# Where a routing scatter starts in a two-block transformer kernel: spread over the second attention, or after its last exponential

**Profiler page.** The page is one execution under the profiler, slowest core; times in us unless marked ns, Lnnn a source line. Parts: engine busy times, 40 slices in busy tenths (PEclk is TensorE's granted clock), DMA queues, the critical chain, the costliest instruction groups (busy, mean ns, idle before and its releaser), DMA issues.

```text
span 795.3 us, 14818 instructions
## 1 busy us (share of the span) xinstructions
PE 587.6 (74%) x4230; PEld 397.9 (50%) x4231; DVE 490.5 (62%) x1456; ACT 323.1 (41%) x790; POOL 230.0 (29%) x326
## 2 busy tenths in 40 slices
PE   5994698998878893799775776444699999999300
PEld 2652464654765552677653554222476666666200
DVE  4657576880588753367673365536576666666668
ACT  2440465767465540455542445120044343343200
POOL 2440000004111250000024344364035555555500
PEclk9995889999988996799986678665899999999755
DMA  6879938000000289120201411462134444444193
GB/s 205 222 249 229 216 105 259 4 2 3 1 1 1 80 253 244 41 93 11 102 29 61 158 58 62 161 250 94 32 104 121 128 124 126 125 122 129 63 410 110
DMA packets 49822, 95.20 MB, mean 120 GB/s; under 512 B 8612, under 2 KB 40556, under 8 KB 48108
## 3 DMA queue, kind: packets, MB, share of 16 engines
q1 hardware_dynamic: 41196, 71.21, 31.1%
q0 software_dynamic: 7424, 19.15, 6.8%
q10 hardware_dynamic: 1152, 4.19, 1.3%
HBM read 58.54 MB, written 35.59 MB: 118 GB/s over the span
## 4 chain that ended last, share of the span: by engine, by line
PE 51%; DVE 23%; issue 7%; DMA 5%; ACT 5%; SPq 3%; another core or an unknown queue 3%; POOL 2%; ACTq 0%; DVEq 0%; POOLq 0%
PE banks L1411 9%; PE banks L1426 7%; PE banks L1203 6%; DVE arena L1978 4%; PE banks L1036 4%; DMA arena<-negT 4%; PE banks L1159 4%; PE banks L1224 3%; DVE mx L1706 3%; PE banks L1420 2%; PE banks L1398 2%; PE banks L1042 2%; PE banks L1206 2%; PE banks L1104 2%
## 5 line engine op out<-in xcount | busy, mean ns | idle before, releaser
L924 ACT ACTIVATE arena<-banks 128x512 f32<-128x512 f32 (+1 forms) x256 | 131.0, 547 | 149.5 <-PE banks L1206 74.9
L1203 PE MATMUL banks<-arena 98*128 98x256 bf16 (+1 forms) x512 | 99.7, 281 | 59.5 <-DMA arena<-negT 30.3
L1709 DVE TENSOR_REDUCE mx<-banks 128x4 f32<-128x1024 f32 (+1 forms) x48 | 58.2, 1223 | 66.1 <-PE banks L1163 42.6
L1203 PEld LDWEIGHTS banks<-arena 98*128 98x128 bf16 x512 | 49.3, 106 | 95.5 <-DMA arena<-negT 31.6
L1706 DVE TENSOR_REDUCE mx<-banks 128x4 f32<-128x1024 f32 x64 | 76.1, 1221 | 32.9 <-PE banks L1159 32.8
L1159 PE MATMUL banks<-arena 96*128 96x256 bf16 (+1 forms) x512 | 90.1, 283 | 5.7 <-DVE mx L1706 3.8
L784 POOL DMA_INDIRECT results_by_token<-attn_w,goes x80 | 79.0, 988 | 36.7 <-issue 34.6
L1411 PE MATMUL banks<-arena,attn_w 128*128 x320 | 83.8, 385 | 1.0 <-issue 0.7
L753 POOL DMA_INDIRECT rows_by_expert<-arena,bpb x64 | 62.7, 980 | 29.6 <-issue 18.0
L981 ACT ACTIVATE attn_w<-attn_w 128x128 f32<-128x128 f32 x80 | 24.8, 310 | 99.8 <-DVE attn_w L1903 96.2
L1159 PEld LDWEIGHTS banks<-arena 96*128 96x128 bf16 x512 | 53.2, 106 | 24.1 <-DVE mx L1706 7.3
(11 more groups left out here) (232 smaller groups left out, 1147.4 us busy)
## 6 DMA issues: line engine op xcount, KB each, us to landing
arena<-parts_dram SPq DMA_DIRECT2D x72, 256.0 KB, 6.9
pvs<-rows_by_expert SPq DMA_DIRECT2D x80, 130.0 KB
parts_dram<-arena SPq DMA_DIRECT2D x24, 384.0 KB, 3.3
arena<-in SPq DMA_DIRECT2D x1, 5376.0 KB
rows_by_expert<-zero SPq DMA_DIRECT2D x1, 4160.0 KB, 23.0
arena<-results_by_token SPq DMA_DIRECT2D x8, 512.0 KB, 12.1
arena<-results_by_token ACTq DMA_DIRECT2D x8, 512.0 KB, 13.2
arena<-in SPq DMA_DIRECT2D x2, 1920.0 KB
```

The source lines that it names most:

```text
L924: act.activation(p_ring[n][:, i % P_RING, :], st_bank[RING_AT[n]["s", b, s] % 3][:, 0:P_WIDTH[n]], ACT.Exp, scale=HD ** -0.5).then_inc(exp ...
L1203: ins = pe.matmul(dst[:, at:at + SEQ - q0], keys, q_rows(n, slice(0, ROWS), s, b, q0, SEQ - q0), start=True, stop=(n == 0))
L1709: ins = dve.tensor_reduce(out, src.rearrange("p (h k) -> p h k", k=nk), AX.X, ALU.max)
```

**Old kernel.**

- time, median of 3 runs: 799.34 us (796.02 to 801.91)
- profiled execution: its time, its span: 797.39 us, 795.3 us
- busy share PE / DVE / ACT / POOL: 74% / 62% / 41% / 29%
- L753 POOL scatters, x64: 62.7 us busy, 980 ns each
- L924 ACT exponentials of both attentions, x256: 131.0 us busy, 547 ns each
- DMA `arena<-parts_dram`, 256 KB: 6.9 us from issue to landing (median)

**Task.**

```python
x = x + L0_attn(layernorm(x))     # 16 heads of 16
x = x + L0_ffn(layernorm(x))      # 8 low-rank experts, best gate
x = x + L1_attn(layernorm(x))     # causal, 16 heads, 4 key/value groups
x = x + L1_ffn(layernorm(x))      # mixture of experts:

flat = hidden.reshape(-1, 256)                    # 2048 tokens
scores = sqrt(softplus(flat @ router_w.T))        # 32 experts
_, idx = top_k(scores + expert_bias, 4)
topv = take_along_axis(scores, idx, 1); topv /= topv.sum(-1) + 1e-20
out = sum over experts of p[:, e] * swiglu(flat, gate_w[e], up_w[e], down_w[e])
out = out + swiglu(flat, shared_gate_w, shared_up_w, shared_down_w)
```

**Change tried.**

1. All 64 scatters are issued after the last exponential of the second attention, in one run that only the last `scale_rows` divides.
2. The batches become 2, 2, 2, 1 and 1 sequences (3, 2, 1, 1, 1 before).
3. The inverse square root takes two cubic steps in place of three quadratic ones (10 operations, 15 before).
4. Chunk 0 of the shared expert moves into the last sequence of the attention, and the other chunks are ordered anew between the last routing steps. Its buffers move from `exps` to `attn_w`.
5. The experts' weights are loaded in other pieces (9 DMAs, 5 before).

```diff
+UP_AT, CLIP_AT, HIDDEN_AT, DOWN_AT, ADD_AT = 1, 2, 6, 8, 12
-BATCHES = ((0, 3), (3, 2), (5, 1), (6, 1), (7, 1))
+BATCHES = ((0, 2), (2, 2), (4, 2), (6, 1), (7, 1))
...
-        sg, su, se, sh = (cut(exps, i * CHUNK, CHUNK) for i in range(4))
+        sg, su, se, sh = (cut(attn_w, i * CHUNK, CHUNK) for i in range(4))
... root_of
-            for _ in range(3):
-                step(eng.tensor_tensor(t, h, y, ALU.mult))
+            for twice, once in ((-10 / 3, 5.0), (-640 / 27, 20480 / 81)):
+                step(eng.tensor_tensor(t, s0, y, ALU.mult))
                 step(eng.tensor_tensor(t, t, y, ALU.mult))
-                step(eng.tensor_scalar(t, t, 1.5, None, ALU.add))
-                step(eng.tensor_tensor(y, t, y, ALU.mult))
+                step(eng.scalar_tensor_tensor(out=t, in0=t, scalar=twice, in1=t, op0=ALU.add, op1=ALU.mult))
+                step(eng.scalar_tensor_tensor(out=y, in0=t, scalar=once, in1=y, op0=ALU.add, op1=ALU.mult))
... sync
+            load_experts(27, 30)
             for b in range(SEQS):
                 stack_maxima(b)
...
-                    load_experts(c * STACK_C // 2 // EW, (c + 1) * STACK_C // 2 // EW)
+                if b == 2:
+                    load_experts(0, 5)
+                elif b == 4:
+                    load_experts(5, 10)
+                    load_experts(22, 24)
+                elif b == 6:
+                    load_experts(10, 16)
+                    load_experts(24, 25)
             sp.wait_ge(divided[1], SEQS * QT)
-            load_experts(3 * STACK_C // 2 // EW, EXPERTS - 2)
+            load_experts(16, 22)
+            load_experts(25, 27)
... gpsimd
-            scale_rows(0)
-            scale_rows(1)
-            scale_rows(2)
-            scale_rows(3)
-            scatter(0, 0, 8)
-            scale_rows(4)
-            scatter(0, 8, 17)
-            scatter(0, 17, 21)
-            scale_rows(5)
-            scatter(0, 21, 24)
-            scatter(1, 0, 3)
-            scatter(1, 3, 7)
-            scale_rows(6)
-            scatter(1, 7, 16)
+            for b in range(SEQS - 1):
+                scale_rows(b)
+            pool.wait_ge(exp_ready[1], SEQS * HEADS)
+            scatter(0, 0, 5)
             scale_rows(7)
-            scatter(2, 0, 6)
-            scatter(2, 6, 8)
+            scatter(0, 5, 16)
+            scatter(1, 0, 16)
+            scatter(2, 0, 16)
             scatter(3, 0, 8)
             scatter(4, 0, 8)
... tensor, after the attention
-                    pe.wait_ge(shared_loaded, 16)
-                    shared_up(0)
+                    shared_up(1)
                     ranks(len(BATCHES) - 2)
                     turn_rows(SEQS - 1)
                     logits(len(BATCHES) - 1)
-                    shared_up(1)
+                    shared_down(1)
+                    shared_up(2)
                     ranks(len(BATCHES) - 1)
                     count()
-                    shared_down(0)
-                    shared_up(2)
+                    shared_down(2)
+                    shared_up(3)
                     spread()
-                    shared_down(1)
-                    shared_up(3)
-                    shared_down(2)
                     shared_down(3)
```

More of the change, by code:

```diff
@@ L272, in two_block_kernel @@
         slots_e = cut(arena, SMALL + 3 * most, most, tile_expert, t=most // EXPERTS)
-        half_s, grow = (cut(arena, SMALL + i * most, most, tile_expert, t=most // EXPERTS) for i in (4, 5))
+        grow = cut(arena, SMALL + 4 * most, most, tile_expert, t=most // EXPERTS)
         part = cut(arena, SMALL + 4 * most, most * TOPK, "p (t k e) -> p t k e", t=most // EXPERTS, k=TOPK)
@@ L519, in root_of @@
             at = slice(first * QT, first * QT + n)
-            s0, h, y, t = soft[:, 0:n, :], half_s[:, 0:n, :], ex[:, 0:n, :], grow[:, 0:n, :]
-            eng.tensor_scalar(h, s0, -0.5, None, ALU.mult)
+            s0, y, t = soft[:, 0:n, :], ex[:, 0:n, :], grow[:, 0:n, :]
             step(eng.tensor_scalar(y.bitcast(I32), s0.bitcast(I32), -0.5, float(0x5F3759DF), ALU.mult, ALU.add))
-            for _ in range(3):
-                step(eng.tensor_tensor(t, h, y, ALU.mult))
+            for twice, once in ((-10 / 3, 5.0), (-640 / 27, 20480 / 81)):
+                step(eng.tensor_tensor(t, s0, y, ALU.mult))
                 step(eng.tensor_tensor(t, t, y, ALU.mult))
-                step(eng.tensor_scalar(t, t, 1.5, None, ALU.add))
-                step(eng.tensor_tensor(y, t, y, ALU.mult))
-            eng.tensor_tensor(sco[:, at, :], s0, y, ALU.mult).then_inc(root_ready, 1)
+                step(eng.scalar_tensor_tensor(out=t, in0=t, scalar=twice, in1=t, op0=ALU.add, op1=ALU.mult))
+                step(eng.scalar_tensor_tensor(out=y, in0=t, scalar=once, in1=y, op0=ALU.add, op1=ALU.mult))
+            eng.scalar_tensor_tensor(out=sco[:, at, :], in0=s0, scalar=729 / 262144, in1=y, op0=ALU.mult, op1=ALU.mult
+                                     ).then_inc(root_ready, 1)
         block = ctx.enter_context(nc.Block())
@@ L615, in _ @@
                 if b in (2, 4, 6):
-                    c = b // CS - 1
                     sp.wait_ge(st_ready[1], b * HEADS)
                     sp.wait_ge(neg_stacked[1], (b + 1) * 32)
-                    load_experts(c * STACK_C // 2 // EW, (c + 1) * STACK_C // 2 // EW)
+                if b == 2:
[6 more added lines that the diff above has]
+                    load_experts(24, 25)
             sp.wait_ge(divided[1], SEQS * QT)
-            load_experts(3 * STACK_C // 2 // EW, EXPERTS - 2)
+            load_experts(16, 22)
+            load_experts(25, 27)
             sp.wait_ge(values_made, 1)
-            load_experts(EXPERTS - 2, EXPERTS)
+            load_experts(30, EXPERTS)
             trips = block_trips(sp)
@@ L906, in copy_rows, with shared_tanh @@
                                ).then_inc(rows_copied, 1)
+            def shared_tanh(c):
+                act.wait_ge(sgu_clipped, c + 1)
+                act.activation(se, sg, ACT.Tanh, scale=0.5).then_inc(stanh_ready, 1)
             def soften(j):
@@ L936, in attention @@
                                 soften(j)
+                        if n and b == SEQS - 1 and s == CLIP_AT + 1:
+                            shared_tanh(0)
                 copy_sums(n, SEQS * ROUNDS - 1)
@@ L964, in _ @@
             attention(1)
+            shared_tanh(1)
             for q in range(QT):
@@ L969, in _ @@
             soften(len(BATCHES) - 1)
-            for c in range(TOKENS // CHUNK):
-                act.wait_ge(sgu_clipped, c + 1)
-                act.activation(se, sg, ACT.Tanh, scale=0.5).then_inc(stanh_ready, 1)
+            shared_tanh(2)
+            shared_tanh(3)
             def copy_xbT(b, p):
@@ L1357, in attention @@
                                 logits(j)
+                        if n and b == SEQS - 1 and s == UP_AT:
+                            pe.wait_ge(shared_loaded, 16)
+                            shared_up(0)
+                        if n and b == SEQS - 1 and s == DOWN_AT:
+                            shared_down(0)
                 values(n, SEQS * ROUNDS - 1)
@@ L1386, in _ @@
             attention(1)
-            pe.wait_ge(experts_loaded, 16 * 5)
+            pe.wait_ge(experts_loaded, 16 * 9)
             pe.wait_ge(blocks_ready, 1)
@@ L1839, in attention @@
                                 find_slots(j)
+                        if n and b == SEQS - 1 and s == CLIP_AT:
+                            shared_clip(0)
+                        if n and b == SEQS - 1 and s == HIDDEN_AT:
+                            shared_hidden(0)
+                        if n and b == SEQS - 1 and s == ADD_AT:
+                            shared_add(0)
                 if n:
@@ L1843, in attention @@
                 if n:
-                    shared_clip(0)
                     top_four(len(BATCHES) - 2)
                     pick_four(len(BATCHES) - 2)
+                    shared_clip(1)
                     find_slots(len(BATCHES) - 2)
+                    shared_hidden(1)
                     read_logits(len(BATCHES) - 1)
+                    shared_add(1)
+                    shared_clip(2)
                     add_soft(len(BATCHES) - 1)
@@ L1851, in attention @@
                     pick_four(len(BATCHES) - 1)
+                    shared_hidden(2)
                     find_slots(len(BATCHES) - 1)
@@ L1885, in _ @@
             attention(1)
-            shared_hidden(0)
-            shared_clip(1)
             count_blocks()
-            shared_hidden(1)
-            shared_add(0)
-            shared_clip(2)
+            shared_add(2)
+            shared_clip(3)
             place_blocks()
-            shared_hidden(2)
-            shared_add(1)
-            shared_clip(3)
             shared_hidden(3)
-            shared_add(2)
             shared_add(3)
@@ L1948, in dve_step_moe @@
                     find_rows(s - 4, q, stored)
-            dve.wait_ge(experts_loaded, 16 * 5)
```

(1 more changed line is left out.)

**Estimate beforehand.** The expert loop's start, 573.94 us before, sets the end. Last exponential near 482, 81 us of scatters to 564, 6 us landing and load: loop near 570, 4 us earlier; 5 us of waits make net about +1: 800 us, 784 to 828.

**After the run.** Slower: a run takes 1.6% more time than it did.

The changed kernel takes 813.37 us (median of 10 runs, 808.81 to 815.78) against 799.02 us before (10 runs, 796.02 to 806.92): a ratio of 1.0155, 95% interval 1.0116 to 1.0194. It is slower by 1.2 to 1.9%. The profiled execution took 815.35 us, its span is 813.4 us, 18.1 us more than before (the medians lie 14.4 us apart, so these two executions overstate the loss by some 4 us).

The account below looks back on a forecast made before the run.

Parts of the forecast that it names:

- no change: Outcome for the whole kernel: time within 1% of the kernel before, chance 0.38.
- The gain in the attention: Second attention: without scatters in it, the last exponential falls near 482 us, 21 us earlier.
- the 44: Attention of the kernel before, ahead of the scatters: 44 exponentials take 50 us, 1.14 us each.
- the 58: Attention: about 58 exponentials are left at 403.94 us; in the kernel before the last ends at 502.99.
- its 470 us: Attention: end of the remaining exponentials at 1.14 us each, before routing and the shared chunk are added.
- 8 us for routing: Attention: two routing batches of two sequences with shorter roots add some 8 us to the exponentials' end.
- 4 for the shared chunk: Attention: the shared expert's chunk moved there adds some 4 us to the exponentials' end.
- The cost of the scatters' own time: Behind the attention: 64 scatters at 0.96 + 0.30 us each take 81 us and end at 564 us.
- The landing and the first block load: Between the scatters' end and the expert loop: last landing and first block load add an estimated 6 us.
- the size of the tail's waits: Routing and shared expert behind the attention, now wholly under scatters: waits like the 6.92 us may recur, put at 5 us.
- the later chain: Tail of routing and shared expert, 71 us before: repeated waits may make it end later than the scatters.

**Why the prediction was right in its parts and off on the outcome.**

The forecast was 800 us, 784 to 828, mostly no change, with a chance of 0.34 that it would be slower; the kernel went from 799.02 to 813.37 us, 1.2 to 1.9% slower.

The main cause of the slower time is the run of 64 scatters that GpSimd issues back to back behind the attention. Beside it VectorE stood 15.41 us and then 39.97 us with its inputs ready, and TensorE, which then waits for VectorE, slowed to one matmul in 2.8 us. So the block table came 102.5 us after the last exponential instead of the 45.1 us that it took when all scatters were held until it was written, and the expert loop started at 589.96 us instead of 573.94. With only the placement undone, the scatters spread over the attention again, the changed kernel took 787.95 us, 0.985 (0.9804 to 0.9897) of the kernel before; with the placement alone added to the kernel before it took 817.34 us, 1.0198 (1.014 to 1.0256).

- **The gain in the attention was right.** The prediction laid the slow exponentials and the waits without a releaser to the scatters and expected the last exponential near 482 us. It ended at 480.56, the granted clock between 420 and 450 us went from 0.67 to 0.94, and from 400 us to the last exponential no wait without a releaser reached 1.5 us, where before there had been several of 6 to 10. The counts of exponentials in the forecast's sum have loads of ScalarE's function table in them (43 for the 44, 56 for the 58), which moves its 470 us to 469. Its 8 us for routing and 4 for the shared chunk were not measured one by one; with the placement alone, so without that chunk and with the old batches and root, the last exponential ended at 476.75.
- **The cost of the scatters' own time was right.** 64 scatters at 1.26 us, 81 us, were to end at 564 us (482 and 81 make 563); they began at 480.86, took 84.1 us, some 3 of them for the last `scale_rows`, and ended at 564.95. That it came within 1 us has a little luck in it: an earlier start and a longer run. The landing and the first block load, estimated at 6 us, took 4.4 us where the scatters set the start. Alone, these terms give a loop start of 564.95 + 4.4 = 569.4 us, 4.6 us earlier than before, as forecast (4 us).
- **The failing step is the size of the tail's waits.** The prediction said that waits like one of 6.92 us seen in the tail of the kernel before "may come several times" and put 5 us on them. They came to 55.4 us on VectorE, and the loop started 20.6 us behind the 569.4: the 5 us in the sum should have been 20.6. The step behind it was to size the waits of one unbroken run by a wait seen beside a short one. In the kernel before the runs of scatters were 8 to 16 long, and this was the longest wait without a releaser:

```profile
448.14 1.23 DVE L1709 TENSOR_REDUCE mx<-banks 128x4 f32<-128x1024 f32 x1 [10.12 <-remote]
```

How the wait depends on the length of the run is not shown: with the scatters spread again, one run of eight went with a wait of 12.76 us, and a run of 16 in the tail with none over 4 us. With the same 64 scatters broken into runs of eight by 4.6 us pauses, no such wait came in the tail and the table was written 46.0 us after the last exponential.
- **So the likeliest case, no change, was wrong**, and the range's upper half held the time. That the tail could become the later chain, the prediction had named; it weighed it too lightly.
- **What the chain of waits should have told:** the prediction's reason for a gain was that engines stop under scatters. Moving all of them onto a tail that is itself a long chain between VectorE and TensorE moves the stops along. The loop's start adds up so: attention 22.4 us earlier, tail (last exponential to loop start) from 70.95 to 109.4 us, 38.5 us longer, net 16.0 us later; the rest of the span is 2.1 us longer. In that rest the first four matmuls with the experts' weights took 2.07 us where those of the kernel before took 1.47 us; TensorE had stood idle from 540 to 579 us, at a granted clock of 0.50. Where the other 1.5 us went is not shown.
- **The rest of the change seems to pay.** With the scatters spread again the tail is 55.3 us instead of 70.95, though the attention, with chunk 0 in it, ends 4.9 us later than before. Which of chunk 0, the new order, the shorter root and the other cut of the scatters' runs brings this was not run apart.

What the scatters hold up is not settled. GpSimd busy with 128 memsets in their place stopped nothing (table 47.3 us after the last exponential), nor did plain transfers of rows of the same size from SyncE's queue (45.1 us). The memsets only write, so GpSimd's reads stay open. The Trainium skill, in "SBUF — State Buffer", section "Who interferes with whom", says that only the port pair shared by VectorE and GpSimd causes contention; by that rule TensorE would not slow down, yet its matmuls came one in 2.8 us here, so if that rule holds, what stops them is no SBUF port.

The Trainium skill, in "Runtime: NRT & Kernel Launch", section "Instruction fetch mechanics", says that each engine streams its instructions in blocks by a DMA queue of its own, mostly hidden. The trace agrees in part: the profile of the changed kernel has two instruction queues, with 29 and 21 packets, not one for each engine. Late loads would be an obvious suspect for the stops, but the packets do not bear it out as they stand. In the changed kernel one moved at 530.8 us, when VectorE's second stop began, and none from there to 587, though the stop ended at 571.03. With the placement alone two moved at 518.7 us, at the start of the 39.31 us stop, and none until 597, though it ended at 558.21. Without scatters in the tail such a packet moved at 514.5 us and VectorE passed the same copy at 514.60. So no packet on record arrives when a stop ends; what VectorE waited for in between stays open.

**What to carry to other kernels.**

When a trace shows engines standing with their inputs ready beside a run of DMAs issued by GpSimd, moving the DMAs elsewhere can move the stops with them; look at what chain runs in the new place, and do not price a stop there by the stops that shorter runs made. Runs of eight with other work of GpSimd between them left the tail free here, in one execution and at the price of a later end of the scatters (823.76 us); the fastest kernel of all, 787.95 us, had them spread over the attention again. And when one change carries several parts, undo the suspect alone: here the other parts, with the scatters spread in another way than before, were worth 1.5% that the placement hid.

**What the runs showed of the hardware that was not expected.**

- A stop of VectorE of nearly the same length, 39.97 and 39.31 us, ahead of the same copy in two kernels whose scatters ended at different distances from it: 6.1 us before the copy in the one, 4.2 us after it in the other. So it does not simply end with the run; whether it has a length of its own, two cases do not show.
- The same copy, passed 2.8 us into a run of eight scatters that followed a 4.6 us pause, was not held at all.
- 2592 packets in 20 us on SyncE's queue, 35.5% of the DMA engines, held up nothing; 560 in 15 us on GpSimd's, 28.5%, went with a stopped VectorE and a TensorE that made one matmul in 2.8 us.
